# Attention probabilities that cross by DMA: six units of an octet in two sets of three, in place of four in two pairs

**Trace summary.** The page is one execution under the profiler, slowest core; times in us unless marked ns, Lnnn a source line. Parts: engine busy times, 40 slices in busy tenths (PEclk is TensorE's granted clock), DMA queues, the critical chain, the costliest instruction groups (busy, mean ns, idle before and its releaser), DMA issues. The chain is left out here.

```text
span 202.6 us, 4103 instructions; the slowest of 8 cores (200.8 to 202.6 us)
## 1 busy us (share of the span) xinstructions
PE 188.3 (93%) x1488; PEld 141.2 (70%) x1488; DVE 144.2 (71%) x293; ACT 141.6 (70%) x262; POOL 79.4 (39%) x127
## 2 busy tenths in 40 slices
PE   8998799999999999999999999999999987999970
PEld 8875687866776775766676585667667663799970
DVE  0057575898998899699968859996886951261683
ACT  2245489999998999899986788998776751111462
POOL 1254673949200280084660408366076515221000
PEclk9999999999999999999999999999999999999998
DMA  5979689988899705358375637558308990000022
GB/s 79 277 140 243 158 167 261 248 233 232 155 241 279 163 2 104 117 95 169 94 155 133 54 107 127 143 136 140 103 2 223 281 318 9 3 2 0 3 104 104
DMA packets 29251, 28.38 MB, mean 140 GB/s; under 512 B 19664, under 2 KB 21648, under 8 KB 29104
## 3 DMA queue, kind: packets, MB, share of 16 engines
q1 hardware_dynamic: 24400, 17.05, 35.8%
q0 software_dynamic: 3968, 10.16, 22.1%
q10 hardware_dynamic: 864, 0.92, 1.6%
HBM read 12.52 MB, written 1.05 MB: 67 GB/s over the span
## 5 line engine op out<-in xcount | busy, mean ns | idle before, releaser
L747 DVE CUSTOM_DVE_ANT_0 ring<-scores,mask 128x1024 f32<-128x1024 f32 x64 | 77.0, 1211 | 5.1 <-PE scores L1009 5.1
L618 ACT ACTIVATE ring<-ring,low 128x1024 f32<-128x1024 f32 x64 | 73.4, 1147 | 8.1 <-DVE low L747 8.0
L996 PE MATMUL bank<-ident,ring 128*128 128x128 f32 x448 | 68.6, 277 | 3.0 <-ACT probsT L603 2.3
L996 PEld LDWEIGHTS bank<-ident,ring 128*128 128x128 f32 x448 | 51.7, 140 | 24.4 <-issue 12.4
L1009 PE MATMUL scores<-k_stack,q_stack 128*128 128x512 f32 x128 | 55.9, 465 | 2.4 <-DMA k_stack<-parts 2.0
L603 ACT ACTIVATE probsT<-bank 128x512 f32<-128x512 f32 x64 | 37.8, 590 | 10.7 <-PE bank L996 9.2
L771 DVE COPY probsT<-bank 128x512 f32<-128x512 f32 x44 | 30.2, 687 | 7.5 <-PE bank L996 7.0
L984 PE MATMUL pv<-probsT,v_rows 128*32 128x256 f32 x448 | 34.0, 385 | 0.1
L1009 PEld LDWEIGHTS scores<-k_stack,q_stack 128*128 128x128 f32 x128 | 22.7, 190 | 3.8 <-issue 2.4
L490 POOL COPY probsT<-k_parts 128x1024 uint16<-128x1024 uint16 x16 | 18.3, 1171 | 14.9 <-DMA k_parts<-xT_sb 14.9
L984 PEld LDWEIGHTS pv<-probsT,v_rows 128*32 128x32 f32 x448 | 13.4, 109 | 10.8 <-issue 5.0
(11 more groups left out here) (101 smaller groups left out, 239.6 us busy)
## 6 DMA issues: line engine op xcount, KB each, us to landing
k_parts<-xT_sb SPq DMA_DIRECT2D x32, 128.0 KB, 3.0
q_stack<-adjT_dram POOLq DMA_DIRECT2D x4, 512.0 KB, 8.1
k_stack<-adjT_dram POOLq DMA_DIRECT2D x4, 512.0 KB, 13.5
mask<-adj_dram POOLq DMA_DIRECT2D x6, 256.0 KB, 7.7
k_stack<-k_parts SPq DMA_DIRECT2D x8, 128.0 KB, 5.3
k_stack<-k_parts POOLq DMA_DIRECT2D x8, 128.0 KB, 4.9
rows<-x_dram SPq DMA_DIRECT2D x1, 1024.0 KB, 12.6
xT_sb<-xT_dram SPq DMA_DIRECT2D x3, 256.0 KB, 6.4
```

What stands on the lines that cost most here:

```text
L618: act.activation(ring[:, e % RING, :], ring[:, e % RING, :], ACT.Exp, bias=low[:, e:e + 1], scale=-1.0, accum_out=sums[:, e // OCT % 2, e ...
L747: nc.vector.tensor_tensor_reduce(ring[:, e % RING, :], scores[:, e % 2, :], mask[:, query_tile(e), :], -SCALE, 3e38, ALU.add, ALU.min, low ...
L996: mm = nc.tensor.transpose(banks[bank][:, c * P:(c + 1) * P], ring[:, t % RING, k * P:(k + 1) * P], ident[:, :])
```

**Starting point.**

| | us |
|---|---|
| time, median of 3 runs | 206.48 (205.55 to 207.55) |
| the profiled execution's own time | 204.46 |
| its span on the slowest core | 202.6 |
| tensor engine busy | 188.3 (93%) |
| VectorE busy | 144.2 (71%) |
| ScalarE busy | 141.6 (70%) |
| GpSimd busy | 79.4 (39%) |

**Reference program.**

```python
# x: (8, 1024, 256) f32, adj: (1024, 1024) int32; 8 heads of 32
q, k, v = (split_heads(x @ W.T + b) for W, b in ((Wq, bq), (Wk, bk), (Wv, bv)))
scores = einsum('bhqd,bhkd->bhqk', q, k) / sqrt(32)
attn = softmax(where(adj == 0, -inf, scores), axis=-1)
x = layernorm(x + merge_heads(einsum('bhqk,bhkd->bhqd', attn, v)) @ Wo.T + bo)
mi, mj = x @ W[:, :256].T, x @ W[:, 256:].T
x = layernorm(x + adj.sum(1)[None, :, None] * (mi + b) + einsum('ij,bjo->bio', adj, mj))
```

**Modification.** Six units of an octet (the first six) cross instead of four (0, 1, 4 and 5), in two sets of three. Each set has its own slot in both buffers, where two slots had been handed round by pairs; the buffers lie one behind the other in `crossing`, over the places that `xT_sb` and `k_parts1` have earlier. The gather of the first set is issued behind the crossing of unit 3, that of the second behind the crossing of unit 5. GpSimd joins a set ahead of the power (`deviation`) and one behind it, and `find_edges` moves ahead of the joins. In the last octet ScalarE takes both banks of units 56, 57, 59, 60, 62 and 63. The scratch space of the DMA descriptors is set to 4096 bytes.

```diff
--- before.py
+++ after.py
@@ -44,10 +44,10 @@
 STEPS = UNITS + PV_STEP + 1
 LAST_GROUPS = tuple((2 * p, 2 * p + 2) for p in range(PAIRS - 1)) + ((NT - 2, NT - 1), (NT - 1, NT))
 
-CROSSED_FIRST, CROSSED_END, CROSSED_PAIRS = 24, 56, (0, 2)
+CROSSED_FIRST, CROSSED_END, CROSSED_SETS, GATHER_BEHIND = 24, 56, ((0, 3), (3, 6)), 3
 BLOCK = P // 2
 KEYS = HALF // P
-ACT_BOTH = (0, 1, 3, 16)
+ACT_BOTH = (0, 1, 3, 16, 56, 57, 59, 60, 62, 63)
 
 
 QUARTER = 2 * P
@@ -78,7 +78,7 @@
 
 def is_crossed(t):
 
-    return CROSSED_FIRST <= t < CROSSED_END and t % OCT // 2 in CROSSED_PAIRS
+    return CROSSED_FIRST <= t < CROSSED_END and t % OCT < CROSSED_SETS[-1][1]
 
 
 def halves_on_pe(t):
@@ -164,13 +164,14 @@
 
         probsT = sb("probsT", [P, OCT, NT, P])
         attnT = sb("attnT", [P, 2, G, 2 * P])
-        xT_sb = sb("xT_sb", [P, QUARTERS, DC, QUARTER])
+        crossing = sb("crossing", [P, 2, HALF * CROSSED_SETS[-1][1]])
+        xT_sb = crossing[:, 0, 0:QUARTERS * DC * QUARTER].rearrange("p (i c n) -> p i c n", i=QUARTERS, c=DC)
         rows = sb("rows", [P, NT, D])
         w_sb = sb("w_sb", [P, DC, 2 * D])
         parts = sb("parts", [P, 4, N], F32R)
         table_loader = sb("table_loader", [P, 1])
         warm_up = sb("warm_up", [P, P], BF16)
-        k_parts1 = sb("k_parts1", [P, 2, N], F32R)
+        k_parts1 = crossing[:, 1, 0:2 * N].bitcast(F32R).rearrange("p (a n) -> p a n", a=2)
         wqk_sb = sb("wqk_sb", [P, G, 2, DC, P])
         wv_sb, wo_sb = (sb(f"w{n}_sb", [P, DC, D]) for n in "vo")
         bqk_sb = sb("bqk_sb", [P, G, 2])
@@ -214,17 +215,17 @@
         first_adj = [x1T[:, t, :, :].rearrange("p c n -> p (c n)").bitcast(BF16) for t in range(2)]
         mlp_banks = [banks[place("mlp", t)[0]] for t in range(NT)]
 
-        halves = xT_sb[:, :, :, :].rearrange("p i c n -> p (i c n)").bitcast(U16).rearrange("p (s m u n) -> p s m u n", s=2, m=2 * KEYS, u=2)
-        words = k_parts1[:, :, :].rearrange("p a n -> p (a n)").bitcast(U16).rearrange("p (s w k u n) -> p s w k u n", s=2, w=2, k=KEYS, u=2)
+        halves, words = ([crossing[:, side, HALF * first:HALF * end].bitcast(U16).rearrange("p (a k u n) -> p a k u n", a=2, k=KEYS, u=end - first)
+                          for first, end in CROSSED_SETS] for side in range(2))
         v_late = wqk_sb[:, :, :, :, :].rearrange("p g w c n -> p (g w c n)").rearrange("p (k g n) -> p k g n", k=KEYS, g=G)
 
-        def pair_of(t):
-
-            return (t - CROSSED_FIRST) // OCT * len(CROSSED_PAIRS) + CROSSED_PAIRS.index(t % OCT // 2)
-
-        def crossed_pairs(o):
-
-            return [t for t in range(OCT * o, OCT * (o + 1), 2) if is_crossed(t)]
+        def set_of(t):
+
+            return next(i for i, (first, end) in enumerate(CROSSED_SETS) if first <= t % OCT < end)
+
+        def crossed_octets(o):
+
+            return o - CROSSED_FIRST // OCT
 
         def turned_place(t, half):
 
@@ -264,7 +265,7 @@
         qk_made, hi_made, lo_made, v_made, v_kept = sem("qk_made"), sem("hi_made"), sem("lo_made"), sem("v_made"), sem("v_kept")
         q_made, q_hi_made, q_lo_made = sem("q_made"), sem("q_hi_made"), sem("q_lo_made")
         crossed, gathered = [sem(f"crossed{r}") for r in range(RING)], [sem(f"gathered{s}") for s in range(2)]
-        joined, v_moved = sem("joined"), sem("v_moved")
+        joined, v_moved = [sem(f"joined{s}") for s in range(2)], sem("v_moved")
         scored, lowered, probs_made = sem("scored"), sem("lowered"), sem("probs_made")
         turned_made = [sem(f"turned_made{b}") for b in range(BANKS)]
         turned_kept = [sem(f"turned_kept{b}") for b in range(BANKS)]
@@ -369,22 +370,22 @@
 
             def cross(t):
 
-                slot = pair_of(t) % 2
+                i = set_of(t)
                 sp.wait_ge(probs_made, t + 1)
-                if pair_of(t) >= 2:
-                    sp.wait_ge(gathered[slot], pair_of(t) // 2 * 64)
-                sp.dma_start_transpose(halves[:, slot, :, t % 2, :], ring[:, t % RING, HALF:N].bitcast(U16)).then_inc(crossed[t % RING], 16)
-
-            def gather_words(t):
-
-                n, slot = pair_of(t), pair_of(t) % 2
-                for unit in (t, t + 1):
-                    sp.wait_ge(crossed[unit % RING], crossings(unit) * 16)
-                if n >= 2:
-                    sp.wait_ge(joined, 2 * (n - 1))
-                for part in range(2):
-                    for word in range(2):
-                        sp.dma_start(words[part * BLOCK:(part + 1) * BLOCK, slot, word, :, :, :], halves[word:P:2, slot, part * KEYS:(part + 1) * KEYS, :, :]).then_inc(gathered[slot], 16)
+                if crossed_octets(t // OCT) > 0:
+                    sp.wait_ge(gathered[i], crossed_octets(t // OCT) * 64)
+                sp.dma_start_transpose(halves[i][:, :, :, t % OCT - CROSSED_SETS[i][0], :].rearrange("p a k n -> p (a k) n"), ring[:, t % RING, HALF:N].bitcast(U16)).then_inc(crossed[t % RING], 16)
+
+            def gather_words(o, i):
+
+                first, end = CROSSED_SETS[i]
+                for t in range(OCT * o + first, OCT * o + end):
+                    sp.wait_ge(crossed[t % RING], crossings(t) * 16)
+                if crossed_octets(o) > 0:
+                    sp.wait_ge(joined[i], crossed_octets(o) * (end - first))
+                for word in range(2):
+                    for part in range(2):
+                        sp.dma_start(words[i][part * BLOCK:(part + 1) * BLOCK, word, :, :, :], halves[i][word:P:2, part, :, :, :]).then_inc(gathered[i], 16)
 
             for h in range(HG):
                 wait_stacked(sp, 1, h)
@@ -395,14 +396,11 @@
                     sp.dma_start(v_late[part * BLOCK:(part + 1) * BLOCK, odd::2, :, :],
                                  v_rows[odd * BLOCK:(odd + 1) * BLOCK, KEYS + 2 * part:KEYS + 2 * part + 2, :, :]).then_inc(v_moved, 16)
             for o in range(CROSSED_FIRST // OCT, CROSSED_END // OCT):
-                pairs = crossed_pairs(o)
-                for t in pairs:
+                for t in range(OCT * o, OCT * o + CROSSED_SETS[-1][1]):
                     cross(t)
-                    if t - 2 in pairs:
-                        gather_words(t - 2)
-                    cross(t + 1)
-                    if t + 2 not in pairs:
-                        gather_words(t)
+                    if t % OCT == GATHER_BEHIND:
+                        gather_words(o, 0)
+                gather_words(o, 1)
 
             for first, end in LAST_GROUPS:
                 if end < NT:
@@ -480,15 +478,15 @@
 
             def join(o, i):
 
-                if i >= len(crossed_pairs(o)):
+                if not is_crossed(OCT * o):
                     return
-                t = crossed_pairs(o)[i]
-                slot = pair_of(t) % 2
-                pool.wait_ge(gathered[slot], (pair_of(t) // 2 + 1) * 64)
-                for u in range(2):
-                    pool.wait_ge(pv_made, t + u - OCT + 1)
-                    pool.tensor_copy(turned_place(t + u, 1).bitcast(U16).rearrange("p k (n w) -> p k n w", w=2),
-                                     words[:, slot, :, :, u, :].rearrange("p w k n -> p k n w")).then_inc(joined, 1)
+                first, end = CROSSED_SETS[i]
+                pool.wait_ge(gathered[i], (crossed_octets(o) + 1) * 64)
+                for u in range(end - first):
+                    t = OCT * o + first + u
+                    pool.wait_ge(pv_made, t - OCT + 1)
+                    pool.tensor_copy(turned_place(t, 1).bitcast(U16).rearrange("p k (n w) -> p k n w", w=2),
+                                     words[i][:, :, :, u, :].rearrange("p w k n -> p k n w")).then_inc(joined[i], 1)
 
             for o in range(2):
                 find_edges(o)
@@ -497,23 +495,23 @@
             pool.wait_ge(x_in, 16)
             pool.tensor_tensor(rows[:, :, :], rows[:, :, :], bo_sb[:, :].unsqueeze(1).broadcast_to([P, NT, D]), ALU.add).then_inc(x_biased, 1)
             for p in range(PAIRS):
+                if p == 0:
+                    find_edges(2)
                 if p < PAIRS - 1:
-                    find_edges(2 * p + 2)
                     guard_cols(2 * p + 2)
                 scale_bias(p)
+                if p < PAIRS - 1:
+                    find_edges(2 * p + 3)
                 if p < PAIRS - 1:
                     join(2 * p + 3, 0)
                 deviation(p)
                 if p < PAIRS - 1:
                     join(2 * p + 3, 1)
-                    find_edges(2 * p + 3)
-                    join(2 * p + 3, 2)
+                    guard_cols(2 * p + 3)
                 bias_x1(p)
-                if p < PAIRS - 1:
-                    join(2 * p + 3, 3)
-                    guard_cols(2 * p + 3)
                 if p < PAIRS - 2:
-                    for i in range(4):
+                    find_edges(2 * p + 4)
+                    for i in range(2):
                         join(2 * p + 4, i)
                 if p == 1:
 
@@ -975,9 +973,10 @@
                         pe.wait_ge(attn_made, o)
```

(7 more changed lines are left out.)

**Predicted.** The prediction took the tensor engine to bound the crossed octets (busy 68.16 of 70 us), with ScalarE's 61.53 us as the floor. It summed 206.5 - 3.3 (fewer transposes) + 0.4 (DMA queue) = 203.6 us, range 200.5 to 208.

**Outcome.** New time over old: 1.052, so slower.

The changed kernel takes 218.04 us (median of 4 runs, 214.64 to 229.28) against 206.01 us for the kernel before (204.24 to 207.55), a ratio of 1.052 with a 95% interval of 1.031 to 1.073: slower by 5%. The ratio leaves out two of its four runs, 218.62 and 229.28 us, as slow ones: they lie over 1.5% above the fastest, and at 229.28 us two cores had a granted clock of 0.82.

The account below looks back on a forecast made before the run.

Parts of the forecast that it names:

- Each octet wins about 0.8 us from eight transposes fewer: Crossed octets, 72 to 142 us: 32 transposes fewer save the tensor engine 4.9 us, about two thirds reaching the end, 3.3 us.
- GpSimd has room for eight joins more: Crossed octets: eight more joins of 1,171 ns, 9.4 us, fit into GpSimd's idle time.
- The DMA queue takes back 0.4 us: Crossed octets: the larger first gather ahead of units 4 and 5's transposes, with a four-row ring, costs 0.4 us.
- The share: DMA queue's share in the crossed octets: 0.56 before, about 0.8 expected with half as much crossing again.
- The strongest way to the other side: Gather delays units 4 and 5 by 2 to 3 us in four octets, VectorE stalls: about 211 us; slower by over 1%, 0.20.
- The last octet counts 0: Last octet: six second banks move from VectorE to ScalarE; tensor engine busy 22.62 of 24 us, so 0 gain.

**Why the prediction was wrong.**

The forecast was 203.6 us, range 200.5 to 208, with 0.20 on slower by over 1%; the time is 218.04. **The main cause is the time that the bigger gathers hold the sync engine's DMA queue.** A gather is the four copies that bring the halves of each word together, a crossing the DMA transpose that empties a row of the ring; both go through the one queue. A set's gather, 786 KB, takes 5.0 to 6.0 us from first packet to last where a pair's took 2.7 to 3.8. The crossing of an octet's fifth unit is queued behind the first set's gather and that of the next octet's first unit behind the second's, and with a ring of four rows VectorE waits for them: 13.9 and 7.5 us of 21.7 in four octets on a core of 211.0 us, and 24.4 us in all on the slowest. With half of each gather left out in three of those octets, and all crossings and joins kept, the ratio to the kernel before fell from 1.052 to 1.0075; with the gathers doubled in the kernel before, and of the change only the descriptors' scratch space, it rose to 1.055.

Step by step:

- *Each octet wins about 0.8 us from eight transposes fewer, 3.3 us in all.* The size held in one octet. With the first gather moved behind the sixth crossing, the first crossed octet ran free of gathers and took 15.6 us instead of 16.6 on one core, 15.4 to 15.8 on six of the eight. That the other three would win it too is not shown: with half of each gather left out they took 51.4 to 53.0 us, against 52.5 before. In the changed kernel nothing of a win is left: the four octets take 82.3 us on a typical core against 69.1.
- *GpSimd has room for eight joins more.* It had: on the slowest core the tensor engine waited 0.4 us for a join in the whole changed kernel, though GpSimd itself waited 32.8 us for the gathers.
- *The DMA queue takes back 0.4 us.* This is the step that failed. The share was put at 0.8 by scaling 0.56 with the bytes, and is 0.94; the four octets' stalls, less what the transposes won, cost 13.2 us. Three things were overlooked. The 3.0 us that one copy of a gather takes to land was scaled as if it were the whole gather, where four are issued 0.6 to 0.65 us apart and finish one behind the other: from first issue to last landing a gather took 4.9 to 5.9 us before (core 2) and takes 7.2 to 8.5 us (core 0). The rate was taken as constant: before, the packets of a gather already rose from 86 ns in the first copy to 154 in the fourth (core 2), the sign of a backlog, and in the changed kernel they rise from 148 to 357, for packets with only half as many bytes again. And the second gather, ahead of the next octet's first crossing, was not counted at all.
- *The strongest way to the other side: units 4 and 5 delayed by 2 to 3 us an octet, about 211 us.* The mechanism was named rightly and given too little weight and size. The longest stall is 5.5 us, and the octets grew by 1.3 to 4.8 us. Only the first of the two crossings was waited for, and a third of the wait was for another unit's.
- *The last octet counts 0.* It took 16.8 us from its first masking to its last instead of 19.0. With the gathers doubled in the kernel before, where ScalarE's list was the old one, it took 18.6 on most cores; but with the new list it took 16.8 to 18.5 in the other variants of the changed kernel. So ScalarE's taking the six second banks is a likely cause of the win and not a shown one; it was not run alone.
- *The clock was left out of the sum.* After a stall in which the tensor engine was busy 2.66 of 6 us its granted clock was at 1.2 GHz for 6.8 us on every core, and what that costs is inside the 13.2 us. Core 6, which sets the kernel's time in that execution with 215.7 us against 211.0, met it again, but fell behind first for another reason: a crossing stood still for about 2.2 us, right behind a 16 KB packet of the instruction queue, and the core was 2.2 us late before its clock fell. The octet behind that fall then took 2.5 us more than on the typical core; how much of it is the clock's stays open. Two cores with a second, shorter fall (3.4 us) took 210.4 us. The standstills were there before the change as well, when no masking waited for a crossing, and the octets took the same on all eight cores.

The order inside the gather (ratio 1.055 when put back, 0.999 when put into the kernel before), its place in the queue (219.58 us or more with it behind the sixth crossing) and shorter rows (1.078) were each tried, and undoing or changing none of them brought the time back. Why the rate falls under a backlog, and why further with rows of 3072 bytes, stays open.

**What to carry to other kernels.**

When copies share one DMA queue with a transfer that frees a buffer, cost the whole group ahead of that transfer, issues and backlog, and compare it with the time that the ring leaves; a share of busy DMA engines does not tell. Rising packet or landing times within one group were the sign here that it already outran the queue, and half as many bytes again then cost nearly double the time. A stall can also lower the tensor engine's clock after it (6.8 us at 1.2 GHz here), and over eight cores the unluckiest one sets the time. Before the clock is blamed for a slow core, compare its trace with a typical core's up to where the two part.

**What the runs showed of the hardware.**

- Copies between partitions (64 destination partitions, every second source partition) begin fast and slow down as the queue fills: 2048-byte packets 86, 88, 117, 159 and then 201 to 209 ns; 3072-byte packets 148, 333, 357 ns and, with eight DMAs in a row, 371 to 408 ns; 1536-byte packets issued at 160 GB/s stay at 67 ns. The steady rates are 166 GB/s for 2048-byte rows and 123 to 140 GB/s for 3072.
- The Trainium skill ("SBUF — State Buffer", section on the DMA port swizzle) puts a transfer that reaches partitions 0 to 63 alone on 8 of 16 ports, with an asymptote near 218 GB/s. The steady rates here lie below that. The first DMA of a gather, before a backlog, lies above it: in the kernel before, its 131 KB into partitions 0 to 63 went at 262 to 274 GB/s in seven of the eight gathers on core 2, by the packet records. Half of each gather goes to the other 64 partitions, and no order of the two halves changed a rate.
- The sync engine issues one such DMA in 0.60 to 0.65 us (eight in 4.95 us), so that cutting a DMA in two doubles the time in which it can issue nothing else.
- A crossing in flight at times stands still, for 1.3 to 2.9 us, and this falls together with a 16 KB packet of the instruction queue: 174 of the 175 such times after 60 us in the eight profiled executions began within 1.4 us of the start of one. The kernel before had them too and lost nothing visible by them; with VectorE waiting for crossings, one of them put a core 2.2 us behind.
